# Transformer up-projection in five single passes of split parts, with the weights split on GpSimd and the query/key projection issued first

## The diff under test

The up-projection's operands are split: the weights `w1` into `w1h` (rounded to fp32r) and `w1l` (the rest), on GpSimd, in four instructions once a layer, and the scaled input `xn2` into `xs2` and `xl2` on VectorE, once a unit. A chunk is then five fp32r matmuls instead of two float32 ones: three over the first 128 features, and two over the last 64, whose rows are loaded twice so that the high and low part of the input lie in one operand of 128 rows. The transposition of the normalized input writes the last 64 features twice for this. On TensorE the chunks and the transposed maxima, weighted values and projection change places, and ScalarE follows the same order. A GELU of one column at the end of ScalarE's turn (`gelu_set`) has the GELU table loaded there. `w1` has its own loads, semaphore and place in the queue.

```diff
+        if vit:
+            w1h, w1l = sb("w1h", [P, 2, F], F32R), sb("w1l", [P, 2, F], F32R)
+            xs2, xl2 = sb("xs2", [P, 2, S], F32R), sb("xl2", [P, S], F32R)
...
+        def load_twice(sp, dst, src, l, n, s):
+
+            part = src[bass.ds(l, 1)].rearrange("a p n -> (a p) n")
+            sp.dma_start(dst[:, 0, :], part[:, 0:n]).then_inc(s, 16)
+            sp.dma_start(dst[0:D2, 1, :], part[0:D2, n:2 * n]).then_inc(s, 16)
+            sp.dma_start(dst[D2:P, 1, :], part[0:D2, n:2 * n]).then_inc(s, 16)
...
+                if not last and b == 4:
+                    sp.wait_ge(w1_step, W1_STEPS * (l + 1))
+                    load_twice(sp, w1, wd["w1"], l + 1, F, w1_loaded)
...
+            def split_w1(l, parts):
+
+                link = chain(pool, w1_step, l, W1_STEPS)
+                link.done = parts[0]
+                pool.wait_ge(w1_loaded, NW1 * (l + 1))
+                if parts[0] == 0:
+                    wait_from(pool, h_done, l * B * FC)
+                for n in parts:
+                    c, g = n % 2, nc.gpsimd
+                    rows = slice(0, D2) if n == 3 else slice(0, P)
+                    raw, hi, lo = w1[rows, c, :], w1h[rows, c, :], w1l[rows, c, :]
+                    if n < 2:
+                        link(g.tensor_tensor(hi, raw, one[rows, :].to_broadcast([P, F]), ALU.mult))
+                    else:
+                        link(g.tensor_tensor(lo, raw, hi, ALU.subtract))
...
             def mlp_up(u, chunks):
 
-                if 0 in chunks:
+                if 0 in chunks and vit:
+                    pe.wait_ge(w1_step, loads_of(u, W1_STEPS))
+                    pe.wait_ge(x2_split, u + 1)
+                if 0 in chunks and tok:
                     pe.wait_ge(wm_loaded, loads_of(u, NM))
                     pe.wait_ge(xn2_ready, 2 * u + 2)
...
-                    for c, k in FULL:
-                        last = mm(ps[:, 5 + 2 * ((m + 1) % 2), 0:S], w1[:, c, m * P:(m + 1) * P], xn2[:, c, :],
-                                  start=(c == 0), stop=(c == 1))
+                    out, cols = ps[:, 5 + 2 * ((m + 1) % 2), 0:S], slice(m * P, (m + 1) * P)
+                    if vit:
+                        mm(out, w1h[:, 0, cols], xs2[:, 0, :], start=True, stop=False)
+                        mm(out, w1h[:, 0, cols], xl2[:, :], start=False, stop=False)
+                        mm(out, w1l[:, 0, cols], xs2[:, 0, :], start=False, stop=False)
+                        mm(out, w1h[:, 1, cols], xs2[:, 1, :], start=False, stop=False)
+                        last = mm(out, w1l[:, 1, cols], xs2[:, 1, :], start=False, stop=True)
...
@@ TensorE, unit
-                if back3:
-                    mlp_up(i - 3, (0,))
-                if back1:
                     max_t(i - 1, 1)
-                if back3:
-                    mlp_up(i - 3, (1,))
+                if back2:
+                    weighted(i - 2, c2, 2)
                 if nxt:
                     project(i + 1, (0, 1))
-                if back2:
-                    weighted(i - 2, c2, 2)
                 if back3:
-                    mlp_up(i - 3, (2,))
+                    mlp_up(i - 3, (0, 1))
                 if now:
                     scores(i, c, 1)
                 if nxt:
                     project(i + 1, (2,))
                 if back3:
-                    mlp_up(i - 3, (3, 4))
+                    mlp_up(i - 3, (2, 3, 4))
...
@@ ScalarE, unit
-                if back3:
-                    hidden(i - 3, (0,))
                 if back1:
                     max_kept(i - 1, 1)
-                if back3:
-                    hidden(i - 3, (1,))
+                if back2:
+                    out_t(i - 2, 2)
                 if nxt:
                     high_parts(i + 1, (0, 1))
-                if back2:
-                    out_t(i - 2, 2)
+                if back3:
+                    hidden(i - 3, (0, 1))
+                if nxt:
+                    high_parts(i + 1, (2,))
                 if back3:
                     hidden(i - 3, (2,))
-                if nxt:
-                    high_parts(i + 1, (2,))
...
+                go(gelu_set[:, :], gelu_set[:, :], ACT.Gelu)
                 if back2:
                     mlp_input_scaled(i - 2)
...
+            def mlp_split(u):
+
+                dve.wait_ge(xn2_ready, 2 * u + 2)
+                wait_from(dve, h_done, u * FC)
+                v.tensor_scalar(xs2[:, :, :], xn2[:, :, :], 1.0, None, ALU.mult).then_inc(x2_rounded, 1)
+                dve.wait_ge(x2_rounded, u + 1)
+                v.tensor_tensor(xl2[:, :], xn2[:, 0, :], xs2[:, 0, :], ALU.subtract)
+                low = xs2[D2:P, 1, :]
+                v.tensor_tensor(low, xn2[D2:P, 1, :], low, ALU.subtract).then_inc(x2_split, 1)
...
                 if now:
                     maxima(i, 0)
+                if back3:
+                    mlp_split(i - 3)
                 if later:
                     input_stats(i + 2)
```

More of the change, by code:

```diff
@@ L165, in attention_stage @@
         w1 = sb("w1", [P, 2, F])
+        if vit:
+            w1h, w1l = sb("w1h", [P, 2, F], F32R), sb("w1l", [P, 2, F], F32R)
+            xs2, xl2 = sb("xs2", [P, 2, S], F32R), sb("xl2", [P, S], F32R)
+            one = sb("one", [P, 1])
+        w1_loaded, w1_step, x2_rounded, x2_split = (sem("mlp_in_weights_loaded"), sem("w1_step"), sem("x2_rounded"),
+                                                    sem("x2_split"))
         b1 = sb("b1", [P, FC])
@@ L172, in attention_stage @@
         rt = [sb(f"rt{n}", [P, 6, T]) for n in range(3)]
-        xh, xh2, xg = sb("xh", [P, T, D]), sb("xh2", [P, T, D]), sb("xg", [P, T, D])
+        xh, xh2, xg = sb("xh", [P, T, D]), sb("xh2", [P, T, 2 * P if vit else D]), sb("xg", [P, T, D])
         xn, xn2 = sb("xn", [P, 2, S]), sb("xn2", [P, 2, S])
@@ L189, in attention_stage @@
         hid = sb("hid", [P, FC, S])
+        gelu_set = sb("gelu_set", [P, 1])
         ln_loaded, w_loaded, wm_loaded = sem("ln1_loaded"), sem("attn_weights_loaded"), sem("mlp_weights_loaded")
@@ L232, in attention_stage @@
             v_loads += [(wo, wd["wo"]), (bo, wd["bo"])]
-        mlp_loads = [(w1, wd["w1"]), (b1, wd["b1"])] if mlp else []
-        mlp_loads += [(ln2, wd["ln2"])] if vit else []
+        mlp_loads = [(b1, wd["b1"])] if mlp else []
+        mlp_loads += [(w1, wd["w1"])] if tok else []
         mlp_loads += [(gb, wd["gb"])] if tok else []
@@ L238, in attention_stage @@
         NL, NV, NM, N2 = 16 * len(ln_loads), 16 * len(v_loads), 16 * len(mlp_loads), 16 * len(w2_loads)
+        NM += 48 if vit else 0
+        NW1, W1_STEPS = 48, 4
         NC = 16 * 4 * CH
@@ L259, in load, with load_mlp @@
                 sp.dma_start(flat[:, 0:src.shape[2]], part).then_inc(s, 16)
+        def load_twice(sp, dst, src, l, n, s):
[3 more added lines that the diff above has]
+            sp.dma_start(dst[D2:P, 1, :], part[0:D2, n:2 * n]).then_inc(s, 16)
+        def load_mlp(sp, l):
+            load(sp, mlp_loads, l, wm_loaded)
+            if vit:
+                load_twice(sp, ln2, wd["ln2"], l, 2, wm_loaded)
         def load_compact(sp, l):
@@ L323, in turn @@
                     sp.wait_ge(h_ready, l * B * FC)
-                    load(sp, mlp_loads, l, wm_loaded)
+                    load_mlp(sp, l)
                 if not first and b == 3:
@@ L351, in _ @@
             load(sp, v_loads, 0, v_loaded)
-            load(sp, mlp_loads, 0, wm_loaded)
+            load_mlp(sp, 0)
+            if vit:
+                load_twice(sp, w1, wd["w1"], 0, F, w1_loaded)
             load(sp, w2_loads, 0, w2_loaded)
@@ L373, in _ @@
             sp.wait_ge(v_loaded, NV * layers)
+            if vit:
+                sp.wait_ge(w1_loaded, NW1 * layers)
             if mlp:
@@ L390, in norm, with body @@
                 link.finished()
-            def body(i, c):
+            def split_w1(l, parts):
[12 more added lines that the diff above has]
+                        link(g.tensor_tensor(lo, raw, hi, ALU.subtract))
+            def body(i, c, l=None):
                 loop = not isinstance(i, int)
@@ L399, in body @@
                     add(i - 2, att, att_ready, att_added, 0)
+                if l is not None:
+                    split_w1(l, (0,))
                 if mlp and back2:
                     norm(1, pool2_step, i - 2, tok)
+                if l is not None:
+                    split_w1(l, (1, 2, 3))
                 if tok and back3:
@@ L414, in _ @@
                 norm(0, pool_step, 1, False)
-            turns(pool, N, body)
+            if vit:
+                pool.wait_ge(cleared, 1)
+                split_w1(0, (0, 1, 2, 3))
+                for i in range(B):
+                    body(i, 0)
+                with pool.Fori(1, layers - 1) as l:
+                    for b in range(B):
+                        body(l * B + b, 0, l if b == 2 else None)
+                for i in range(N - B, N + 3):
+                    body(i, 0, layers - 1 if i == N - B + 2 else None)
+            else:
```

(39 more changed lines are left out.)

## What the kernel has to compute

```python
out = x                                   # [8, 256, 192], float32
for l in range(8):
    out = out + _msa(_layernorm(out, ln1_g[l], ln1_b[l]), qw[l], qb[l], kw[l], kb[l], vw[l], vb[l])   # 12 heads of 16
    h = _layernorm(out, ln2_g[l], ln2_b[l])
    h = jax.nn.gelu(h @ w1[l].T + b1[l], approximate=False)      # up-projection, 192 -> 768
    out = out + (h @ w2[l].T + b2[l])                            # down-projection, 768 -> 192
```

## Where the time went without the edit

| what | value |
|---|---|
| profiled execution | 3067.77 us, span 3066.0 us |
| TensorE busy, whole span | 2480.6 us (81%) |
| from 700 to 1400 us (transformer stage): TensorE busy | 657.76 of 700 us, granted clock 0.99 |
| there: ScalarE busy, VectorE busy, GpSimd busy | 468.54 us, 429.55 us, 189.59 us |
| there: mean busy share of the DMA engines | 0.42 |
| up-projection of the transformer (L567), whole stage | 410.4 us in 1536 records |
| GELU (L770), whole stage | 180.8 us in 384 instructions |
| one unit, from a GELU at 1199.59 to the same one at 1223.51 | 23.92 us |

### One profiled run, no edit

How to read it: one execution, slowest core, us unless ns; L and a number is a source line. 1 busy time by engine, 2 the same in 40 slices (tenths; PEclk the granted TensorE clock), 3 DMA queues, 4 the chain that set the end, 5 groups by cost and what they waited for, 6 DMA issues and landing times. The chain is left out here.

```text
span 3066.0 us, 59174 instructions
## 1 busy us (share of the span) xinstructions
PE 2480.6 (81%) x17304; PEld 1891.0 (62%) x17304; DVE 1522.3 (50%) x4205; ACT 1464.8 (48%) x2997; POOL 528.0 (17%) x2089
## 2 busy tenths in 40 slices
PE   1677727999999999999999999985558926768998
PEld 1455524666666666666666666662347914548998
DVE  2455445665665656656566565623234444443222
ACT  0233303666666666666666666652213402433442
POOL 2011111222222222222222222220000000000000
PEclk8788855999999999999999999997758957778999
DMA  5322014344444444344433444400104323312000
GB/s 88 79 54 54 2 44 87 81 96 98 97 87 94 86 98 87 85 107 96 96 84 83 98 94 101 87 10 18 37 3 174 136 41 79 78 30 78 0 0 21
DMA packets 254757, 219.99 MB, mean 72 GB/s; under 512 B 73648, under 2 KB 246704, under 8 KB 254640
## 3 DMA queue, kind: packets, MB, share of 16 engines
q1 hardware_dynamic: 248880, 217.07, 30.7%
q0 software_dynamic: 768, 1.57, 0.4%
q10 hardware_dynamic: 4992, 0.02, 0.1%
HBM read 150.53 MB, written 68.03 MB: 71 GB/s over the span
## 5 line engine op out<-in xcount | busy, mean ns | idle before, releaser
L943 DVE TENSOR_REDUCE vit_mx<-vit_ps 128x4 f32<-128x1024 f32 x384 | 470.3, 1225 | 366.9 <-PE vit_ps L478 366.6
L742 ACT ACTIVATE vit_pt<-vit_ps 128x512 f32<-128x512 f32 x768 | 417.0, 595 | 178.7 <-PE vit_ps L501 177.9
L567 PE MATMUL vit_ps<-vit_xn,vit_w 128*128 128x256 f32 x1536 | 410.4, 400 | 8.0 <-ACT vit_xn L761 4.3
L567 PEld LDWEIGHTS vit_ps<-vit_xn,vit_w 128*128 128x128 f32 x1536 | 278.6, 195 | 85.9 <-issue 38.1
L577 PE MATMUL vit_ps<-vit_w,vit_hid 128*128 128x192 f32 x1536 | 299.9, 339 | 0.6 <-ACT vit_hid L770 0.6
L770 ACT ACTIVATE vit_hid<-vit_ps,vit_b 128x256 f32<-128x256 f32 x384 | 180.8, 471 | 190.0 <-PE vit_ps L567 189.2
L577 PEld LDWEIGHTS vit_ps<-vit_w,vit_hid 128*128 128x128 f32 x1536 | 244.4, 189 | 25.8 <-ACT vit_hid L770 1.0
L478 PE MATMUL vit_ps<-vit_ks,vit_qs 48*128 48x256 f32 x1536 | 199.6, 339 | 42.6 <-DMA vit_ks<-query_key_parts 39.2
L478 PEld LDWEIGHTS vit_ps<-vit_ks,vit_qs 48*128 48x128 f32 x1536 | 118.6, 191 | 163.0 <-issue 142.0
L519 PE MATMUL vit_ps<-vit_pt,vit_va 128*32 128x256 f32 x3072 | 209.7, 391 | 0.0
L501 PE MATMUL vit_ps<-vit_qs,vit_ks 64*128 64x256 f32 x1536 | 188.8, 310 | 2.9 <-ACT vit_pt L742 2.9
(11 more groups left out here) (366 smaller groups left out, 4548.8 us busy)
## 6 DMA issues: line engine op xcount, KB each, us to landing
query_key_parts<-vit_cq SPq DMA_DIRECT2D x128, 384.0 KB, 2.8
vit_qs<-query_key_parts SPq DMA_DIRECT2D x384, 96.0 KB, 3.0
vit_ks<-query_key_parts SPq DMA_DIRECT2D x384, 96.0 KB, 3.6
moe_w<-in_moe_w_dram SPq DMA_DIRECT2D x16, 768.0 KB, 4.4
moe_w<-in_moe_w_dram SPq DMA_DIRECT2D x16, 576.0 KB, 5.0
query_key_parts<-tok_cq SPq DMA_DIRECT2D x16, 384.0 KB, 3.0
vit_w<-in_vit_w_dram SPq DMA_DIRECT2D x8, 768.0 KB, 4.1
query_key_parts<-l_cq SPq DMA_DIRECT2D x16, 384.0 KB, 2.8
```

The source lines that it names most:

```text
L567: last = mm(ps[:, 5 + 2 * ((m + 1) % 2), 0:S], w1[:, c, m * P:(m + 1) * P], xn2[:, c, :], start=(c == 0), stop=(c == 1))
L742: go(pt[:, hd, :, :].rearrange("p t s -> p (t s)"), ps[:, 3 + a, :], ACT.Exp, scale=SCALE).then_inc(p_ready, 1)
L943: v.tensor_reduce(mx[:, p // HALF, p % HALF, :], ps[:, 0:2, :].rearrange("p a (t s) -> p (a t) s", t=T), AX.X, ALU.max).then_inc(mx_done, 1)
```

## On the chip

Slower: a run takes 1.8% more time than it did.

The kernel became slower: 3125.07 us (median of 4 runs) against 3071.64 us (median of 3), ratio of the means 1.0181, 95% interval 1.0152 to 1.0210. A fourth run of the kernel before took 3234.4 us, in a slow state, and is left out. The profiled execution took 3126.97 us, span 3124.9 us.

The account below looks back on a forecast made before the run. Ordinary units were taken as bound by TensorE's in-order queue plus its waits. Savings of 1.84 and 0.53 us against 1.75 and 0.31 us gave -0.31 us a unit, about 20 us over 64 units: 3050 us, range 2985 to 3100.

Parts of the forecast that it names:

- the sum: Per transformer unit on TensorE: -1.84 - 0.53 + 1.75 + 0.31 = -0.31 us, over 64 units about 20 us less.
- the saving in the middle of a unit: TensorE's up-projection chunks: shorter passes save 1.84 us a unit, all counted as kept except the sixth chunk's 0.31 us.
- the price of the new wait: Transposition of the maxima on TensorE: standing for ScalarE's scalings was counted as +1.75 us a unit.
- the new wait: TensorE before the maxima's transposition: most of what the passes save goes to waiting for ScalarE, 1.75 us a unit.
- the passes: Up-projection on TensorE: 30 single passes take 3.83 us a unit instead of 5.67 us, 1.84 us less.
- the projection's wait for the kept maxima: TensorE's projection, held up behind the first GELU and its table load: this wait goes, 0.53 us a unit.
- the sixth chunk's saving: Last up-projection chunk: its 0.31 us is lost, as the transposition behind it already waits for VectorE.
- GpSimd's split: Splitting the up-projection weights on GpSimd (Pool): about 8 us a layer, claimed to fit in idle time.
- The other side named in the prediction: Shorter chunks wait for GELU on ScalarE: 0.9 us more a unit, 3108 us; slower overall was given chance 0.26.

## Review

### Why the prediction was wrong

The prediction was 3050 us, a gain of 20 us, from a sum of -0.31 us in each of 64 units (a unit is one sequence in one layer); the kernel lost 53 us. Two terms of the sum failed: the saving in the middle of a unit, and the price of the new wait.

**The main cause of the loss** is the new order together with the early load of GELU's table. ScalarE loads the table (1.28 us) ahead of the two scalings, and TensorE's transposition of the maxima, which needs them, now stands where a chunk of the up-projection used to fill the time: TensorE waits 1.92 us, and in 19 of 42 ordinary units it then works at half clock. (Of the eight units of a layer, ordinary ones are all but the one at the layer change and the fourth behind it; the usual unit is an ordinary one at full clock.) With the order and the table load alone, on the kernel before, the time was 3165.41 us against 3079.36 us. With the table load alone taken out of the kernel after, it was 3058.14 us; with the sixteen weighted passes put ahead of the transposition as well, 3040.07 us, both against 3071.8 us. Five passes and the splits are a gain, then; the order and the early load cost more than they bring.

**Right: the new wait.** The prediction said that most of the saving would be handed to a wait of TensorE for ScalarE, of 1.75 us. It is 1.92 us in an ordinary unit.

**Right: the passes.** Five passes were put at 0.64 us against 0.945 us for a chunk of two float32 matmuls. The first chunk's five passes are 0.66 us from the second's:

```profile
1249.41 0.36 PE L637 MATMUL vit_ps<-vit_xs,vit_w1h 128*128 128x256 f32 x1
...
1250.07 0.28 PE L637 MATMUL vit_ps<-vit_xs,vit_w1h 128*128 128x256 f32 x1
```

Also right: the projection's wait for the kept maxima, 0.53 us a unit, goes, and the sixth chunk's saving, 0.31 us, is mostly lost: the transposition behind it waits 0.45 us for VectorE instead of 0.20 us on average.

One ordinary unit before, and one after whose clock stayed at 1.00, from the first scores on:

```profile
1264.32 0.50 PE L478 MATMUL vit_ps<-vit_ks,vit_qs 48*128 48x256 f32 x4
...
1271.08 0.50 PE L478 MATMUL vit_ps<-vit_ks,vit_qs 48*128 48x256 f32 x4
...
1273.87 0.50 PE L478 MATMUL vit_ps<-vit_ks,vit_qs 48*128 48x256 f32 x4
```

```profile
886.20 0.50 PE L538 MATMUL vit_ps<-vit_ks,vit_qs 48*128 48x256 f32 x4
...
888.85 0.33 PE L551 MATMUL vit_ps<-ident,vit_nm 128*128 128x128 f32 x1 [1.91 <-ACT vit_xn L790]
...
892.35 0.50 PE L538 MATMUL vit_ps<-vit_ks,vit_qs 48*128 48x256 f32 x4
...
893.42 0.70 PE L508 MATMUL vit_ps<-vit_xn,vit_wc 128*128 128x256 f32 x2 [0.57 <-DVE vit_cq L1006]
...
895.27 0.19 PEld L637 LDWEIGHTS vit_ps<-vit_xs,vit_w1h 128*128 128x128 f32 x1 [0.17 <-ACT vit_hid L841]
...
896.06 0.50 PE L538 MATMUL vit_ps<-vit_ks,vit_qs 48*128 48x256 f32 x4
```

**Wrong, first: the sum took every saving in the middle of the unit as kept.** From a unit's second scores to its third the prediction had three chunks of 0.64 us in place of two of 0.945 us, no change. These rows give 3.71 us (892.35 to 896.06); before, it was 2.79 us (1271.08 to 1273.87): +0.92 us. With the projection ahead of the chunks and the chunks shorter, TensorE comes back to the projection's third tile before VectorE has written the low parts of the first two, and waits 0.57 us; a chunk also waits 0.17 us for the GELU two chunks back. From the first scores to the second a unit at full clock takes 6.15 us (886.20 to 892.35) where before it took 6.76 us (1264.32 to 1271.08): -0.61 us, better than the -0.34 us that the sum implied. Together +0.31 us, as the usual unit was measured, 24.14 us against 23.83 us; the sum had -0.31 us.

**Wrong, second: the wait was counted at its length only.** "TensorE stands there for 1.75 us" left out what follows: after two microseconds almost without work the granted clock is 0.50 in the stretches measured from 1222.4 to 1224.4, behind a wait that ends at 1221.37, and sixteen weighted passes take 1.91 us instead of 1.07 us. From that transposition to the second scores it is 5.20 us; behind a wait just as long after which the clock stayed up it is 3.50 us (888.85 to 892.35). With the wait filled by sixteen repeated passes the same stretch ran at full clock, 3.55 us. That run got no faster as a whole (3141.55 us), since the passes cost time where there was no such wait; but its ordinary units show the size: their excess over the usual length fell from 22.9 us to 0.4 us.

**Wrong, third and smaller: GpSimd's split was to fit in idle time.** It takes 6.6 us a layer (about 8 us were estimated), but once a layer VectorE normalizes beside it, and its instructions of 0.34 us then take up to 1.99 us:

```profile
931.94 1.98 DVE L1057 TENSOR_SCALAR vit_xh<-x_stream,vit_mv,vit_rt 128x128 f32 x1
932.01 3.70 POOL L435 TENSOR_TENSOR vit_w1l<-vit_w,vit_w1h 128x768 fp32r<-128x768 f32 x2
933.84 1.96 DVE L1056 TENSOR_SCALAR vit_xh<-x_stream,vit_mv,vit_rt 128x128 f32 x1
935.72 0.34 DVE L1057 TENSOR_SCALAR vit_xh<-x_stream,vit_mv,vit_rt 128x128 f32 x1
936.11 0.33 PE L616 MATMUL vit_ps<-ident,vit_xh 128*128 128x128 f32 x1 [1.44 <-DVE vit_xh L1057]
```

TensorE's wait behind it comes to 10.1 us in seven layers. What it costs in the end was not measured alone: TensorE's next wait there, for a transfer, is shorter than before, and the seven units at a layer change together grew by 2.3 us.

The account over seven layers (56 units), where the kernel after took 43.1 us more than the one before (1414.0 against 1370.9 us): 13.0 us are the longer usual unit (0.31 us in 42 units), 22.3 us the added excess at half clock in the ordinary units, 7.7 us the fourth units and the layer changes, in which the causes are mixed. The spans of the two profiled executions differ by 58.9 us (3124.9 against 3066.0); the other 15.8 us lie outside these layers and were not taken apart.

**The other side named in the prediction**, chunks that wait for GELU and make 0.9 us more a unit, 3108 us in all, has the right direction and the wrong cause: the chunks wait 0.17 us for GELU. That 0.9 us is close to the 0.92 us measured between the second and the third scores is luck.

### What to carry to other kernels

Before an instruction is moved forward on an engine that works in order, look up what filled the time until its operand was ready: here a 0.945 us chunk, and no faster pass replaced it. A table load that is moved off one path lands on another: here its engine idled for 0.46 us where the load of 1.28 us was put, and the rest delayed the scalings. Price a wait of TensorE twice, at its length and at what runs at half clock behind it, and measure the second by filling the wait with passes, looking at the units that have it and not only at the whole time.

### What the runs showed of the hardware that was not expected

A recurring wait well under a unit's length pulls TensorE's clock down, but not each time: a wait of 1.9 us stood in nearly every ordinary unit, and 19 of the 42 were more than half a microsecond over the usual 24.14 us. The lengths cluster at 24.1, 25.1 and 25.8 us, so a fall costs about 1.0 or 1.65 us; in the units of 25.1 us the projection's wait of 0.57 us for VectorE is gone, in those of 25.8 us it is there. Where the wait was 0.97 us, with the table loaded late, no ordinary unit was as much over its usual length; with waits of 1.5 us for VectorE's split, 9 of 42 were.

VectorE's normalizing instructions of 128x128, 0.34 us alone, took up to 1.99 us in all seven layers in which they ran beside GpSimd's split (rows above); its maxima, which read PSUM, took 1.22 us beside it as elsewhere.

ScalarE's table load takes 1.28 us (1218.01 to 1219.29), and the one-column GELU starts right behind it:

```profile
1219.30 0.20 ACT L874 ACTIVATE vit_gelu<-vit_gelu 128x1 f32<-128x1 f32 x1
```

The Trainium skill ("ScalarE: Activation LUTs", section "What ACT_TABLE_LOAD costs") gives about 1283 ns for the load, which the trace agrees with, and a drain of about 1380 ns besides, which no row here shows behind it.
